# The complex feed-forward by three real products, with the third product in another PSUM bank

### Which function is being tuned?

```python
x = x + attn_a(layernorm(x), w_q, w_k, w_v, w_o)      # 16 heads of 64, rope, softmax
x = x + ffn(layernorm(x))
x = x + attn_b(layernorm(x), Wqkv, bqkv, Wproj, bproj, gamma)  # one head of 1024, decay mask in blocks of 128
x = x + ffn(layernorm(x))

def ffn(x):
    W_real, W_imag = unfold_tt(G1_R, G2_R), unfold_tt(G1_I, G2_I)   # 512 x 512 each
    x_real, x_imag = split(x, 2, axis=-1)                           # 512 columns each
    out_real = x_real @ W_real.T - x_imag @ W_imag.T + bias_real
    out_imag = x_real @ W_imag.T + x_imag @ W_real.T + bias_imag
    return concatenate([out_real, out_imag], axis=-1)
```

### What was edited?

The feed-forward's matrix [R, I; -I, R] of 1024x1024 is replaced by three matrices of 512x512, R, -(R+I) and I-R. With a tile's halves xr and xi and their sum, out_real = (xr+xi)R - xi(R+I) and out_imag = (xr+xi)R + xr(I-R). TensorE does twelve products of 128x512 a tile in place of sixteen: eight into the two banks of before, then, once VectorE has made the sum of the halves (`sum_parts`), four into a third bank. VectorE adds the two banks to the residual first, then the third bank to both halves. The third bank is bank 4 in the third stage, so the transposes into it wait for the addition (`xf`) of the tile before; in the fourth stage it is one of the two score banks, with a wait for the addition before the first scores of a block, and one for the last exponentials ahead of one feed-forward in four. GpSimd forms the three matrices. The core of the diff:

```diff
@@ -51,6 +51,7 @@
 O_WO = O_R4
 O_M = O_R4 + 16384
+O_XS = O_R4 + 28672
 O_TAB = 167936
 O_XR = 184320
...
@@ -105,7 +106,7 @@
     out_t = nc.dram_tensor("out", [SEQ, S, E], F32, kind="ExternalOutput").ap()
     xscr = nc.dram_tensor("xscr", [SEQ, S, E], F32, kind="Internal").ap()
-    mscr = nc.dram_tensor("mscr", [128, 8, 1024], BF16, kind="Internal").ap()
+    mscr = nc.dram_tensor("mscr", [128, 4, 1536], BF16, kind="Internal").ap()
     mqkscr = nc.dram_tensor("mqkscr", [128, 8, 1024], BF16, kind="Internal").ap()
     wvpscr = nc.dram_tensor("wvpscr", [128, 8, 1024], BF16, kind="Internal").ap()
...
@@ -230,9 +231,9 @@
                 sy.wait_ge(sem["vf"], 32 * (q + 1))
                 if q == 0:
-                    sy.wait_ge(sem["ms"], 16 * 16)
+                    sy.wait_ge(sem["ms"], 12 * 16)
                     sy.wait_ge(sem["bbs"], 16)
-                sy.dma_start(out=bv(O_M, 8192), in_=mscr[:, :, :]).then_inc(sem["wm"], 16)
+                sy.dma_start(out=bv(O_M, 6144), in_=mscr[:, :, :]).then_inc(sem["wm"], 16)
                 sy.dma_start(out=browf, in_=AP(bffn.tensor, 0, [[0, 128], [1, 1024]])).then_inc(sem["brow"], 16)
                 sy.dma_start(out=browb, in_=AP(bbscr.tensor, 0, [[0, 128], [1, 1024]])).then_inc(sem["brow"], 16)
...
@@ -364,17 +365,20 @@
                     g_.wait_ge(sem["bb"], 1)
-                    acc, prod = fv(O_XR + 8192, 512), fv(O_XR + 10240, 512)
+                    g_.wait_ge(sem["bbs"], 16)
+                    real, imag, prod = fv(O_R4 + 28672, 512), fv(O_XR + 8192, 512), fv(O_XR + 10240, 512)
                     j = 0
-                    for var in range(2):
-                        for kc in range(4):
+                    for kc in range(4):
+                        for var in range(2):
+                            acc = (real, imag)[var]
                             for c in range(4):
                                 par = j % 2
                                 for jj in ((0, 1) if j == 0 else (j + 1,)):
                                     if jj < 32:
-                                        vv, kk, cc = jj // 16, jj // 4 % 4, jj % 4
+                                        kk, vv, cc = jj // 8, jj // 4 % 2, jj % 4
                                         o = O_XR + (jj % 2) * 4096
                                         g_.dma_start(out=fv(o, 512), in_=aexp[vv, cc, kk * 128:(kk + 1) * 128, :]).then_inc(sem[f"mld{jj % 2}"], 16)
...
@@ -388,16 +392,17 @@
                                     g_.tensor_tensor(out=acc, in0=acc, in1=prod, op=ALU.add).then_inc(sem["mm"], 1)
                                     g_.wait_ge(sem["mm"], n.up("mm"))
-                            b = var * 4 + kc
-                            o1, o2 = bv(O_R, 512), bv(O_R + 1024, 512)
-                            if b:
-                                g_.wait_ge(sem["ms"], 32 * b)
-                            g_.tensor_copy(out=o1, in_=acc).then_inc(sem["mo"], 1)
-                            g_.tensor_scalar(out=o2, in0=acc, scalar1=1.0 - 2.0 * var, scalar2=None, op0=ALU.mult).then_inc(sem["mo"], 1)
-                            g_.wait_ge(sem["mo"], n.up("mo", 2))
-                            at = 512 * var
-                            g_.dma_start(out=mscr[:, kc, at:at + 512], in_=o1).then_inc(sem["ms"], 16)
-                            g_.dma_start(out=mscr[:, 4 + kc, 512 - at:1024 - at], in_=o2).then_inc(sem["ms"], 16)
+                        o1, o2, o3 = bv(O_R, 512), bv(O_R + 1024, 512), bv(O_R4 + 30720, 512)
+                        if kc:
+                            g_.wait_ge(sem["ms"], 48 * kc)
+                        g_.tensor_copy(out=o1, in_=real).then_inc(sem["mo"], 1)
+                        g_.tensor_tensor(out=prod, in0=real, in1=imag, op=ALU.add).then_inc(sem["mm"], 1)
+                        g_.tensor_tensor(out=o3, in0=imag, in1=real, op=ALU.subtract).then_inc(sem["mo"], 1)
+                        g_.wait_ge(sem["mm"], n.up("mm"))
+                        g_.tensor_scalar(out=o2, in0=prod, scalar1=-1.0, scalar2=None, op0=ALU.mult).then_inc(sem["mo"], 1)
+                        g_.wait_ge(sem["mo"], n.up("mo", 3))
+                        for h, o in enumerate((o1, o2, o3)):
+                            g_.dma_start(out=mscr[:, kc, 512 * h:512 * h + 512], in_=o).then_inc(sem["ms"], 16)
                 g_.wait_ge(sem["qm"], 32 * q + 8)
                 load_group(2)
...
@@ -450,6 +455,17 @@
                            bv(O_W + (g % 2) * 12288 + 8192 + c * 512, 256), c)
                 return i
+            def feed_forward(xa, xsum, b, b1):
+                for c in range(4):
+                    mm(bank(b + 1), xa(c), bv(O_M + (c * 1536 + 1024) * 2, 512), c, 3)
+                    i = mm(bank(b), xa(4 + c), bv(O_M + (c * 1536 + 512) * 2, 512), c, 3)
+                i.then_inc(sem["fh"], 1)
+                t.wait_ge(sem["xsu"], n.up("xsu"))
+                for c in range(4):
+                    i = mm(bank(b1), bv(xsum + c * 256, 128), bv(O_M + c * 3072, 512), c, 3)
+                i.then_inc(sem["fm"], 1)
             def half_rope(g, j, ab, b, c):
...
@@ -649,6 +665,9 @@
                         t.wait_ge(sem["nma"], 48 * q + 16 + i)
                         t.wait_ge(sem["tea"], 48 * q + 16 + i - 1)
+                        if i >= 2:
+                            t.wait_ge(sem["xf"], 32 * q + i - 1)
                         transposes(4, 0).then_inc(sem["tpa"], 1)
                     if i < NT:
...
@@ -669,10 +688,7 @@
                         if 32 * q + i - 1:
                             t.wait_ge(sem["xf"], 32 * q + i - 1)
-                        for c in range(8):
-                            for h in range(2):
-                                m = mm(bank(2 + h), xt(c, (i - 1) * 128, 128), mat(O_M, c, h * 512, 512), c)
-                        m.then_inc(sem["fm"], 1)
+                        feed_forward(lambda c: xt(c, (i - 1) * 128, 128), O_XS + (i % 2) * 1024, 2, 4)
                     if i >= 2:
                         if i == 2:
...
@@ -702,7 +718,7 @@
-                def tail(i):
+                def tail(i, b1):
                     if 1 <= i <= NT:
...
@@ -711,10 +727,10 @@
                         t.wait_ge(sem["tea"], 48 * q + 32 + i - 1)
                         t.wait_ge(sem["xf"], 32 * q + 16 + i - 2)
-                        for c in range(8):
-                            for h in range(2):
-                                m = mm(bank(6 + h), bv(O_XT4 + (i % 2) * 2048 + c * 256, 128), mat(O_M, c, h * 512, 512), c)
-                        m.then_inc(sem["fm"], 1)
+                        if i % 4 == 3:
+                            t.wait_ge(sem["eb"], 64 * q + 16 * min(i // 4 + 2, 4))
+                        feed_forward(lambda c: bv(O_XT4 + (i % 2) * 2048 + c * 256, 128), O_XS + (i % 2) * 1024, 6, b1)
                 for s in range(4):
...
@@ -727,6 +743,8 @@
                         k = q * 64 + s * 16 + kt
+                        if kt == 0 and s:
+                            t.wait_ge(sem["xf"], 32 * q + 16 + 4 * s - 3)
                         if kt == 1:
                             t.wait_ge(sem["te"], q * 4 + s + 1)
...
@@ -735,7 +753,7 @@
                         m.then_inc(sem["sb"], 1)
                     if s:
-                        tail(4 * s - 1)
+                        tail(4 * s - 1, u % 2)
                     for qt in range(4):
                         i = 4 * s + qt
...
@@ -749,10 +767,10 @@
                         m.then_inc(sem["avm"], 1)
                         if qt < 3:
-                            tail(i)
-                tail(15)
-                tail(16)
-                tail(17)
+                            tail(i, u % 2)
+                tail(15, u % 2)
+                tail(16, u % 2)
+                tail(17, u % 2)
                 fence()
...
@@ -788,6 +806,18 @@
                 v.tensor_scalar(out=bv(O_XH + xh * 2048, 1024), in0=x_, scalar1=mv[:, k:k + 1], scalar2=rstd[:, k + 1:k + 2],
                                 op0=ALU.subtract, op1=ALU.mult).then_inc(sem["nm" + a], 1)
+            def sum_parts(out, in0, in1):
+                v.tensor_tensor(out=out, in0=in0, in1=in1, op=ALU.add).then_inc(sem["xsu"], 1)
+            def add_products(x_, b, b1):
+                v.wait_ge(sem["fh"], n.up("fh"))
+                v.tensor_tensor(out=x_, in0=ps[:, b * 512:(b + 2) * 512], in1=x_, op=ALU.add).then_inc(sem["xh"], 1)
+                v.wait_ge(sem["fm"], n.up("fm"))
+                v.wait_ge(sem["xh"], n.up("xh"))
+                v.tensor_tensor(out=x_.rearrange("p (h c) -> p h c", h=2), in0=AP(ps, b1 * 512, [[4096, 128], [0, 2], [1, 512]]),
+                                in1=x_.rearrange("p (h c) -> p h c", h=2), op=ALU.add).then_inc(sem["xf"], 1)
             def link(inst):
...
@@ -920,6 +950,13 @@
                 for i in range(NT + 1):
+                    if i >= 1:
+                        v.wait_ge(sem["tea"], 48 * q + 16 + i)
```

(18 more changed lines are left out.)

### What did one profiled run look like?

The page is one execution under the profiler, slowest core; times in us unless marked ns, Lnnn a source line. Parts: engine busy times, 40 slices in busy tenths (PEclk is TensorE's granted clock), DMA queues, the critical chain, the costliest instruction groups (busy, mean ns, idle before and its releaser), DMA issues.

```text
span 2577.9 us, 46759 instructions; the slowest of 8 cores (2569.4 to 2577.9 us)
## 1 busy us (share of the span) xinstructions
PE 2294.3 (89%) x16408; PEld 1131.5 (44%) x16408; DVE 1234.5 (48%) x1680; ACT 1416.4 (55%) x1755; POOL 413.1 (16%) x410
## 2 busy tenths in 40 slices
PE   3759989999888998999974799999987899999997
PEld 2325545554334444444433355555533444444443
DVE  4747756666425442222234466666654544222223
ACT  5319979999932333222216399999998233322221
POOL 5038800000003321111120000000000333101111
PEclk8879989999989999999986899999999899999999
DMA  8444430004411120111135120200050321011111
GB/s 186 70 141 135 129 67 18 18 17 79 107 74 67 66 74 33 43 48 54 53 84 154 29 41 17 41 18 18 18 115 1 131 74 67 33 42 50 50 57 66
DMA packets 61743, 166.63 MB, mean 65 GB/s; under 512 B 13522, under 2 KB 29906, under 8 KB 59604
## 3 DMA queue, kind: packets, MB, share of 16 engines
q1 hardware_dynamic: 51028, 119.60, 14.1%
q0 software_dynamic: 10496, 44.05, 8.5%
HBM read 130.04 MB, written 39.85 MB: 66 GB/s over the span
## 4 chain that ended last, share of the span: by engine, by line
PE 75%; DVE 8%; POOL 4%; issue 4%; DMA 3%; ACT 2%; SPq 2%; DVEq 0%; ACTq 0%; POOLq 0%
PE ps L441 40%; PE ps L539 25%; PE ps L527 8%; DMA arena<-x 2%; PE ps L445 2%; POOL arena L389 1%; DVE bnst L772 1%; POOL arena L387 1%; SPq L197 1%; DMA arena<-bexp 1%; SPq L215 1%; ACT arena L1019 1%; DVE arena L817 1%; POOL arena L396 0%; DMA arena<-wqkv_a 0%
## 5 line engine op out<-in xcount | busy, mean ns | idle before, releaser
L441 PE MATMUL ps<-arena 128*128 128x512 bf16 (+1 forms) x5392 | 1206.5, 382 | 55.1 <-DVEq L765 15.5
L1065 ACT ACTIVATE arena<-ps 128x1024 bf16<-128x1024 f32 x1024 | 997.9, 1025 | 167.4 <-PE ps L527 156.6
L539 PE MATMUL ps<-arena 64*128 64x512 bf16 (+1 forms) x7296 | 910.2, 359 | 32.5 <-DMA arena<-wqkv_a 12.6
L441 PEld LDWEIGHTS ps<-arena 128*128 128x128 bf16 x5392 | 497.0, 100 | 616.1 <-issue 100.6
L539 PEld LDWEIGHTS ps<-arena 64*128 64x128 bf16 x7296 | 393.6, 94 | 405.4 <-issue 262.3
L527 PE MATMUL ps<-arena 64*128 64x512 bf16 x2048 | 412.8, 385 | 48.5 <-DMA arena<-arena 28.3
L1011 ACT ACTIVATE rstd<-mv,cpool 128x1 f32<-128x1 f32 x128 | 37.4, 292 | 347.2 <-DVE mv L776 287.7
L895 DVE RECIPROCAL arena<-arena 128x512 f32<-128x512 f32 x64 | 214.6, 3353 | 7.0 <-DVE arena L890 0.5
L445 PE MATMUL ps<-identb,arena 128*128 128x128 bf16 x1024 | 87.5, 235 | 136.5 <-ACT arena L1040 94.8
L772 DVE BATCH_NORM_STATS2 bnst<-arena 128x6 f32<-128x512 f32 x256 | 164.7, 685 | 90.0 <-DMA arena<-x 45.5
L527 PEld LDWEIGHTS ps<-arena 64*128 64x128 bf16 x2048 | 122.1, 95 | 188.5 <-issue 127.4
(11 more groups left out here) (108 smaller groups left out, 1277.9 us busy)
## 6 DMA issues: line engine op xcount, KB each, us to landing
arena<-x SPq DMA_DIRECT2D x64, 512.0 KB, 4.1
arena<-arena SPq DMA_DIRECT2D x512, 32.0 KB, 1.9
xscr<-arena SPq DMA_DIRECT2D x32, 512.0 KB, 2.6
arena<-xscr SPq DMA_DIRECT2D x32, 512.0 KB, 3.7
out<-arena SPq DMA_DIRECT2D x32, 512.0 KB, 2.6
arena<-wqkv_a POOLq DMA_DIRECT2D x8, 1536.0 KB, 14.5
arena<-aexp POOLq DMA_DIRECT2D x32, 256.0 KB, 3.4
arena<-bexp POOLq DMA_DIRECT2D x32, 256.0 KB, 3.6
```

The costliest lines, as they stand in the source:

```text
L441: return t.matmul(out, lhsT, rhs, start=(c == 0), stop=(c == last), skip_group_check=True)
L539: i = t.matmul(banks[w], l_[hf * 64:hf * 64 + 64, :], r_[hf * 64:hf * 64 + 64, :], start=start, stop=stop, tile_position=(hf * 64, 0), ski ...
L1065: c.activation(out=bv(O_P + (k % 6) * 2048, 1024), in_=ps[:, b * 512:(b + 2) * 512], func=AF.Exp, scale=0.125).then_inc(sem["ex"], 1)
```

### What were the times without the change?

| | |
|---|---|
| time, median of 3 runs | 2581.6 us (2579.16 to 2637.85) |
| profiled execution, its own time | 2579.55 us |
| its span, slowest core (all cores) | 2577.9 us (2569.4 to 2577.9) |
| busy: PE / DVE / ACT / POOL | 2294.3 / 1234.5 / 1416.4 / 413.1 us |
| share of the chain that ended last: PE / DVE / POOL | 75% / 8% / 4% |
| granted TensorE clock, mean of the slowest core | 0.951 |
| line 441 (all products of 128 rows of depth), PE | 5392 instructions, 1206.5 us |

### What was expected?

TensorE was taken to bound both stages touched; 27.5 us from the fourth stage, less 2, plus 3 from the third, made about 28 us of gain. Forecast 2553 us, from 2540 to 2570.

### What happened to the run time?

Slower: a run takes 1.7% more time than it did.

The changed kernel is slower. It took 2613.6, 2620.1 and 2634.1 us; against the kernel before the ratio is 1.0166, interval 1.01 to 1.0232, where 0.99 had been forecast. In some executions of every kernel the cores of one die or of both show a lower granted clock and take longer (the first four of the changed kernel, the profiled one among them, with a median of 2671.1 us); the times and ratios in this document leave them out, and rows are read only from cores and sequences that were not slowed. The rows after the change are those of core 2 (span 2593.5 us, clock 0.949).

What follows compares the result with a forecast made beforehand.

Steps and rivals of the forecast that it cites:

- the third stage's turn: Third stage: the turn goes from 11.25 to about 11.35 us, so nothing is gained in regular turns.
- the sum can be made well ahead: Fourth stage: VectorE makes the sum of the halves well ahead, so the feed-forward stays open on TensorE's path.
- the closed loop: Third stage: transposes into bank 4 wait for the previous tile's feed-forward addition on VectorE, starting at about 875.0, not 874.86.
- 0.86 us for each of 32 feed-forwards: Fourth stage: four products fewer per feed-forward save nearly all of 27.5 us, less some 2 us of waits.
- the wait that was priced at 2 us: Fourth stage: a tail must now wait for a block's last exponentials, costing some 2 us.
- The turns with the query product: Third stage: these turns, three of sixteen, keep their 0.86 us, counted as 3 us for both sequences.
- GpSimd's preparation: GpSimd's preparation has about as many operations as before; counted at nothing.
- The way to the other side: Third stage: new 0.7 us gaps lower TensorE's clock, 1.8 us in each of 24 turns, about 2596 us; slower by over 2%: 0.03.

Runs made afterwards that it cites:

- both waits gone: Changed kernel with third product in bank 5, sum behind the attention output's addition, GpSimd's second bias over 16 of 1024 columns: 2559.3 us, ratio 0.9908 to before.

### Why was the prediction wrong?

The prediction held that the kernel would gain 28 us, nearly all in the fourth stage, with the third stage all but unchanged. It came out 1.7% slower (1 to 2.3%).

**The main cause, and the step that failed.** The prediction worked out that the third stage's turn would go from 11.25 to about 11.35 us: it put the second addition into VectorE's chain and left the sum of the halves out, as work that fits into idle time (of the fourth stage it said that the sum can be made well ahead; for the third it had no term). The turn became 12.99 us. The sum stands in VectorE's program ahead of the addition of the attention's output, and it can start only when ScalarE has copied the transposes out; so it ties both engines into one chain, at the end of which stand the transposes for which TensorE waits 2.43 us in a regular turn. And it is long: GpSimd adds a bias at that moment (804.66 to 807.01), and the sum, which has both operands in SBUF as GpSimd's addition has, runs from 805.53 to 807.30, 1.77 us, where it takes 0.42 us alone. Of the 24.4 us that a sequence loses in the third stage, 14.0 are this wait: with GpSimd's addition cut to 16 of 1024 columns the sum took 0.43 us, the turn 11.64 us and the kernel 2583.2 us, level with the kernel before. The rest is in the main the sum's place in the program, with a little for the bank: with the third product in the other transposes' bank and the sum behind the addition, the third stage was 13.7 us shorter than with that bank alone, GpSimd's addition still there, and the kernel took 2579.4 us. The parts overlap and cannot be added up; the place was not moved without the bank. With both waits gone the third stage took 287.4 us, less than the 290.0 of before, and the kernel 2559.3 us, ratio 0.9908.

**The bank.** The prediction saw the closed loop in the wait of the transposes for the third product's bank. The loop that counts does not hang on that bank: with the third product in a bank that needs no such wait the turn stayed at 12.98 us, and only 3 us a sequence were won. The wait is where TensorE's idle time shows, not where it comes from.

**The fourth stage: right mechanism, wrong size.** The prediction took 0.86 us for each of 32 feed-forwards, less 2: 25.5 us. The change made in the fourth stage alone gained 16 us (2567.3 us, ratio 0.9938). The regular turn fell as computed, from 11.21 to 10.34 us between additions of neighbouring tiles, but only ten of a sequence's sixteen feed-forwards lie in such turns. Three lie at the crossings from one block of queries to the next, which took 41.88, 41.53 and 41.05 us before and 41.22, 41.22 and 41.94 after (core 2, first sequence); at the third of them TensorE waits 1.60 us for the last exponentials, the wait that was priced at 2 us for the whole kernel. Three come at the end of the sequence, where TensorE waits for VectorE, which makes two additions for each tile there: from the last attention addition to the last feed-forward addition it took 16.9 us instead of 16.5 in the first sequence, and 17.2 in the second, where it had been 14.8 (on most other cores 16.5). So these six feed-forwards gain nothing, and 2 x (8.7 - 0.4 to 0.7) is 16 to 17 us, as measured.

**The rest.** The turns with the query product were to keep 0.86 us each; they went from 25.7 to 25.6 us (one in each sequence to 27.2). GpSimd's preparation was counted at nothing, and nothing speaks against that: the first addition of the third stage starts at 769.7 us where it started at 771.3 (core 2). The way to the other side that the prediction named, a lower clock behind the third stage's gaps, is seen, but it is not the cause. Behind most gaps of 2.43 us sixteen products took 3.62 us as before; behind some they took 5.30 us, about the first half of them at half the rate (kernel after, core 2):

```profile
880.56 0.61 PE L450 MATMUL ps<-identb,arena 128*128 128x128 bf16 x8 [2.43 <-DVE arena L819]
881.00 5.30 PE L446 MATMUL ps<-arena 128*128 128x512 bf16 x16
```

The granted clock is 0.70 from 880.5 to 886.2 and 1.00 in the same stretch of a turn without the loss (827.3 to 833.0). The price is small, because the chain through VectorE and ScalarE goes on meanwhile: such turns took 13.3 us in place of 13.0, and only one turn with the query product in each sequence lost 1.6 us. That is some 2 of the 24.4 us, where the prediction had counted 1.8 us in every turn for this case. The granted clock from the first to the last addition of attention A's output went from 0.98 to 0.95.

What stays open: the fastest execution lies 34 us above the median before, where the stages explain 31, and the two others another 6 and 20 us above it, on cores whose clock is 0.928 to 0.936. No run was made for that.

### What carries over to other kernels?

An operation that looks small enough for an engine's idle time has to be placed in that engine's program order before it is priced: find what it waits for, and what stands behind it. Here 0.42 us of work, put ahead of a residual addition, tied ScalarE's copies into VectorE's chain and undid a saving of 0.86 us of TensorE in each turn. And look at what GpSimd does at that moment if the operation has two operands in SBUF.

### What did the runs show of the hardware?

VectorE's wait for GpSimd does not appear as idle time in these profiles: it lengthens the instruction. The sum's 0.42 us became 1.77 us in the turns where GpSimd's addition had begun first, and it ended 0.29 us after that addition (807.30 and 807.01); in the kernel with the sum moved behind the addition of the attention's output it ended 0.28 us after (813.59 and 813.31). The Trainium skill, "SBUF — State Buffer", section "Who interferes with whom", says that a VectorE instruction with two SBUF inputs contends with a GpSimd instruction that reads SBUF, that the ports they share are an exclusive lock, and that the order of issue decides which of the two is blocked; the trace agrees with these times. It agrees in the other order too (kernel after, core 2; the first two lines are that order, the last two the usual one):

```profile
791.10 0.43 DVE L811 TENSOR_TENSOR arena<-arena 128x512 bf16<-128x512 bf16 x1
791.15 2.58 POOL L426 TENSOR_TENSOR arena<-arena 128x1024 f32<-128x1024 f32 x1 [3.41 <-DVE arena L807]
...
804.66 2.35 POOL L426 TENSOR_TENSOR arena<-arena 128x1024 f32<-128x1024 f32 x1 [3.42 <-DVE arena L807]
...
805.53 1.77 DVE L811 TENSOR_TENSOR arena<-arena 128x512 bf16<-128x512 bf16 x1 [1.01 <-ACT arena L1063]
```

At 791.10 the sum came first and kept its 0.43 us, and GpSimd's addition took 2.58 us in place of 2.35. The two feed-forward additions, which have one operand in PSUM, run under GpSimd's other addition (811.88 to 814.23) at 1.22 and 1.23 us, the 1.22 of the kernel before.
